# A recurrent layer gated by a mixture of experts on one core: all eight recurrence chunks ahead of the experts instead of six, with the row scatters and the weight splits dealt out anew

## The chip, the cores and the metric

The kernel runs on one core of a Trainium2 chip. The metric is the device time of one execution in microseconds. The engines are TensorE (PE, with its weight loads as PEld), VectorE (DVE), ScalarE (ACT), GpSimd (POOL) and SyncE (SP), which here issues DMAs. Each engine works through its own list of instructions in order; semaphores tie the lists together.

## The reference

```python
xn = layernorm(x)                          # x: (8, 512, 256), 4096 rows
# recurrent half
q = xn @ Wq;  v = xn @ Wv                  # 16 heads of 16
states[t] = sigmoid(beta) * states[t-1] + v[t]      # along the 512 positions
y = layernorm(q * states) * ln_g + ln_b
s = (y * silu(xn @ Wg)) @ Wo
# experts: 8, each row goes to its best two
logits = xn @ router.T
gates = softmax of the two largest logits
h = xn @ w_in[e].T;  a, b = split(h)       # hidden 512
moe = sum over the two of gate * (silu(a) * b @ w_out[e].T) + bias
out = x + s * silu(moe)
```

## The kernel before

The rows are 32 tiles of 128; a chunk is four tiles, one of the 8 sequences of 512 positions. Every matmul operand is kept as two f16 halves, a high and a low one, and each product takes three matmuls (the helper `three`, line 1017). So each value that goes into a matmul is converted on ACT (high half) and then subtracted on DVE (low half).

The program has these stages, written out by hand for each engine.

1. Layer norm of x, transposes, router logits, the choice of two experts (`choose`), the counting of ranks and the places of the rows in the experts' lists (`count`, `place`, in two groups of 16 tiles). `place` ends with an instruction that counts the semaphore `routed`.
2. POOL scatters each tile of rows with its metadata twice (once for each expert) into a list in DRAM, `slots_dram`: 64 indirect DMAs (`scatter`, line 430). The first `SCATTERS_FIRST` = 14 go out as soon as the first group is routed, and then up to `SCATTERS_EACH` = 11 behind each chunk's normalisation.
3. Beside that, the recurrence of the first `EARLY` = 6 chunks (`recur`). For chunk c PE projects v, DVE runs the scan along the positions (L867), multiplies with q (L875, the product), PE transposes the result (L1118), DVE takes the statistics (L887, L894), POOL turns them into a scale and a shift (`rstd`, four small instructions, L392 to L395, called normalisation below), and ACT applies these (L625, `z`). A chunk later PE transposes z back (L1085), ACT scales it by ln_g and ln_b (`affine`, L576), DVE multiplies with the gate (`times_gate`, L910), ACT and DVE split the product (L585, L913), and PE projects it out (`project_out`), to be kept as `s_all` (L594).
4. In each of these six chunks the expert weights of four pieces of 128x1024 words come in through four buffers (`wst`), ACT makes their high half (L589) and DVE their low half (L901, the pieces). SP loads a buffer again when DVE is through with it (`w_lo_ready`).
5. The experts: 39 blocks of 256 or 128 rows of one expert. PE transposes the rows of a block, computes the hidden layer in two halves and the outputs of the block before; ACT and DVE do the silu, the product and the splits in each half (`halves`), DVE the gates (L944), POOL the scatter of the outputs into `y_dram`. These wait for all 64 scatters of the rows, since a block's rows may come from any tile.
6. Behind the last block: the recurrence of chunks 6 and 7 in other buffers (`late_buffers`); the outputs are loaded chunk by chunk, both contributions of a row summed (`sum_y`), on POOL for chunks 1 to 4 (`SUMS_POOL`, line 505) and on DVE for the others, silu on ACT, the product with s on DVE (`finish`), the residual added on POOL for six chunks (`X_POOL`, line 501) and on DVE for two, and the result stored.

The order of work on POOL around the scatters is these lines:

```python
done = SCATTERS_FIRST
scatter(0, done)
for c in range(EARLY):
    if c >= 1:
        pool.wait_ge(z_ready, c)
    rstd(0, y_var, c + 1, y_rstd)
    end = min(done + SCATTERS_EACH, N_SCATTERS)
    scatter(done, end)
    done = end
```

## Time and profile before

| | |
|---|---|
| median of 3 runs | 545.41 us (540.21 to 545.64) |
| profiled execution | 546.16 us, span 544.4 us |
| granted TensorE clock, mean | 0.942 |
| PE busy | 450.0 us (83%) |
| DVE busy | 319.4 us (59%) |
| POOL busy | 271.2 us (50%) |
| ACT busy | 217.0 us (40%) |
| DMA | 63.85 MB, 117 GB/s in the mean |

The busy shares are means over stages with different limits: PE is busy nearly always in the experts' stage and much less ahead of it and behind it. A stage is read from the windows and from each engine's instructions in order of time. The busy times of POOL hold the issue of an indirect DMA, not its transfer. A row of the order of time gives the start, the duration, the engine, the line, the operation, what it writes and reads, how many instructions were merged, and in brackets how long the engine was idle before and for whom.

### The profile page before, as it was taken

The numbers are of one execution on the slowest core, as the hardware profiler recorded it, in microseconds if no ns is written. First come the engines' busy times: TensorE is split into PE (matmuls) and PEld (weight loads), VectorE is DVE, ScalarE is ACT, GpSimd is POOL, SyncE is SP. The second block draws the span as 40 slices with busy tenths as digits, with TensorE's granted clock in tenths as the row PEclk, the third lists the DMA queues.
The fourth block names the chain that finished last, engine by engine and source line by source line (L and its number), as shares of the span: only waits on it lengthen the run. The fifth ranks groups of instructions, "written<-read, shape, count | busy, mean of one in ns | idle before, by whom it ended". The sixth has DMA issues, their size and how long they took to land.

```text
span 544.4 us, 12875 instructions
## 1 busy us (share of the span) xinstructions
PE 450.0 (83%) x3798; PEld 358.0 (66%) x3799; DVE 319.4 (59%) x599; ACT 217.0 (40%) x354; POOL 271.2 (50%) x546
## 2 busy tenths in 40 slices
PE   1866688479679989999999999999999878889522
PEld 1753345246358868888888888888888766656311
DVE  4898799486455535454454554544445433348976
ACT  4863256356563333333233333333333322216450
POOL 4717878787741343434344344343433443335784
PEclk9999798798789999999999999999999998999756
DMA  8802629964523143312212212122121111019644
GB/s 256 285 3 99 223 79 291 323 214 146 203 71 106 50 145 120 116 45 72 58 57 78 58 59 68 47 78 58 58 68 48 61 43 30 12 44 367 246 154 154
DMA packets 40826, 63.85 MB, mean 117 GB/s; under 512 B 4702, under 2 KB 29537, under 8 KB 40801
## 3 DMA queue, kind: packets, MB, share of 16 engines
q1 hardware_dynamic: 32512, 45.41, 26.5%
q0 software_dynamic: 6480, 16.92, 8.8%
q10 hardware_dynamic: 1808, 1.19, 0.7%
q8 instruction: 15, 0.25, 0.2%
q14 instruction: 11, 0.08, 0.1%
HBM read 40.00 MB, written 24.42 MB: 118 GB/s over the span
## 4 chain that ended last, share of the span: by engine, by line
issue 34%; POOL 22%; DMA 17%; PE 12%; DVE 10%; POOLq 2%; ACT 2%; DVEq 0%; SPq 0%; ACTq 0%
DMA y_dram<-rows_raw 15%; POOL slots_dram L430 7%; PE bankC L1017 4%; PE bankB L1017 3%; PE bankA L1017 3%; POOL y_dram L476 2%; POOL stat L394 2%; DMA w_raw<-x_in 2%; DVE w_raw L910 1%; PE bankD L1085 1%; POOL rows_raw L467 1%; POOL spare L459 1%; POOL rows_raw L463 1%; POOL rows_raw L455 1%; POOL spare L474 1%
## 5 line engine op out<-in xcount | busy, mean ns | idle before, releaser
L1017 PE MATMUL bankA<-rows_raw,w_raw 128*128 128x256 f16 (+1 forms) x936 | 104.4, 266 | 3.9 <-DVE rows_raw L924 2.6
L1017 PE MATMUL bankC<-w_raw,rows_raw 128*128 x852 | 100.8, 274 | 4.7 <-issue 4.6
L1017 PE MATMUL bankB<-rows_raw,w_raw 128*128 128x256 f16 (+1 forms) x936 | 104.1, 265 | 0.0
L1017 PEld LDWEIGHTS bankA<-rows_raw,w_raw 128*128 x936 | 87.0, 99 | 16.8 <-issue 5.5
L1017 PEld LDWEIGHTS bankB<-rows_raw,w_raw 128*128 x936 | 87.2, 98 | 10.9 <-issue 0.2
L1017 PEld LDWEIGHTS bankC<-w_raw,rows_raw 128*128 128x128 f16 x852 | 81.7, 98 | 19.0 <-issue 8.1
L430 POOL DMA_INDIRECT slots_dram<-rows_raw,pos_i x64 | 75.9, 1187 | 30.5 <-issue 20.1
L476 POOL DMA_INDIRECT y_dram<-rows_raw x71 | 72.5, 1021 | 30.5 <-issue 30.5
L934 DVE TENSOR_TENSOR rows_raw<-rows_raw 128x512 f16<-128x512 f32 (+1 forms) x78 | 50.3, 644 | 52.4 <-ACT rows_raw L653 52.4
L930 DVE SCALAR_TENSOR_TENSOR rows_raw<-rows_raw,bankA 128x512 f32<-128x512 f32 (+1 forms) x39 | 24.9, 639 | 90.2 <-ACT rows_raw L648 90.2
L648 ACT ACTIVATE rows_raw<-bankA 128x512 f32<-128x512 f32 (+1 forms) x39 | 21.8, 559 | 127.3 <-PE bankA L1017 127.3
L653 ACT ACTIVATE rows_raw<-rows_raw 128x512 f16<-128x512 f32 (+1 forms) x78 | 46.1, 591 | 56.1 <-DVE rows_raw L930 56.1
L474 POOL TENSOR_TENSOR spare<-spare 128x1 f32<-128x1 f32 x39 | 7.5, 193 | 97.7 <-DVE rows_raw L944 97.7
L455 POOL TENSOR_TENSOR rows_raw<-rows_raw,blk_e 128x2 f32<-128x2 f32 x39 | 7.2, 185 | 64.0 <-DMA y_dram<-rows_raw 64.0
L930 DVE SCALAR_TENSOR_TENSOR rows_raw<-rows_raw,bankB 128x512 f32<-128x512 f32 (+1 forms) x39 | 25.0, 640 | 22.5 <-ACT rows_raw L648 22.5
L944 DVE SCALAR_TENSOR_TENSOR rows_raw<-bankC,rows_raw 128x256 f32<-128x256 f32 x71 | 31.4, 480 | 8.2 <-PE bankC L1017 6.9
L1085 PE MATMUL bankD<-ident,work 128*128 128x128 f32 x64 | 13.6, 384 | 27.3 <-ACT work L625 27.3
L648 ACT ACTIVATE rows_raw<-bankB 128x512 f32<-128x512 f32 (+1 forms) x39 | 21.8, 559 | 29.6 <-PE bankB L1017 29.6
L625 ACT ACTIVATE work<-bankD,stat 128x256 f32<-128x256 f32 x32 | 15.4, 562 | 41.9 <-POOL stat L395 41.9
L1085 PEld LDWEIGHTS bankD<-ident,work 128*128 128x128 f32 x64 | 11.0, 199 | 30.6 <-ACT work L625 30.2
L1143 PE MATMUL bankD<-ident,rows_raw 128*128 128x128 f32 x138 | 22.4, 281 | 8.0 <-DMA rows_raw<-slots_dram 7.9
L901 DVE SCALAR_TENSOR_TENSOR w_raw<-work,w_raw 128x1024 f32 (+1 forms) x24 | 27.6, 1211 | 0.0
(175 smaller groups left out, 676.7 us busy)
## 6 DMA issues: line engine op xcount, KB each, us to landing
work<-w_exp_in SPq DMA_DIRECT2D x24, 512.0 KB, 5.6
rows_raw<-slots_dram SPq DMA_DIRECT2D x32, 260.0 KB, 2.7
w_raw<-y_dram SPq DMA_DIRECT2D x8, 1024.0 KB, 13.3
w_raw<-x_in SPq DMA_DIRECT2D x9, 512.0 KB, 4.5
out<-w_raw SPq DMA_DIRECT2D x8, 512.0 KB, 2.9
work<-x_in SPq DMA_DIRECT2D x7, 512.0 KB
slots_dram<-fill SPq DMA_DIRECT2D x9, 260.0 KB, 6.2
y_dram<-rows_raw POOLq DMA_INDIRECT x71, 2.5
```

The costliest lines, as they stand in the source:

```text
L430: pool.indirect_dma_start(out=slots_dram, out_offset=bass.IndirectOffsetOnAxis(slot, 0), in_=row, in_offset=None, bounds_check=SLOTS - 1, ...
L476: pool.indirect_dma_start(out=y_dram, out_offset=bass.IndirectOffsetOnAxis(dest[i][:, s:s + 1], 0), in_=ys[i][:, s, :], in_offset=None, bo ...
L625: last = act.activation(z[:, j, :], bankD[:, j // 2, j % 2 * D:j % 2 * D + D], ACT.Identity, bias=stat[0][:, 2, j:j + 1], scale=stat[0][:, ...
L648: act.activation(sil[j][:, :, 0:n], AB[j][:, :, 0:n], ACT.Silu, scale=1.0 / WSCALE).then_inc(sil_ready, 1)
L653: act.activation(g_hi[i][:, 2 * j:2 * j + 2, 0:n], g32[j][:, :, 0:n], ACT.Copy)\
L901: dve.scalar_tensor_tensor(w_lo[:, piece], wst[:, i % STAGES, :], WSCALE, w_hi[:, piece], ALU.mult, ALU.subtract).then_inc(w_lo_ready, 1)
L930: dve.scalar_tensor_tensor(g32[j][:, :, 0:n], sil[j][:, :, 0:n], 1.0 / WSCALE, AB[j][:, :, BLOCK:BLOCK + n], ALU.mult, ALU.mult).then_inc( ...
L934: dve.tensor_tensor(g_lo[i][:, 2 * j:2 * j + 2, 0:n], g32[j][:, :, 0:n], g_hi[i][:, 2 * j:2 * j + 2, 0:n], ALU.subtract).then_inc(g_split, 1)
L944: last = dve.scalar_tensor_tensor(ys[i][:, s, :], bankC[:, i, s * D:s * D + D], gate_c[i][:, s:s + 1], half_bias, ALU.mult, ALU.add)
L1017: last = pe.matmul(out_ap, lhsT, rhs, start=(n == 0), stop=(n == len(todo) - 1))
L1085: last = pe.transpose(bankD[:, m, j * P:j * P + P], z[:, j, m * P:m * P + P], ident32[:, :])
L1143: last = pe.transpose(slots_ps_of(b, i)[:, k, s * P:s * P + P], slot_in[i][:, s, k * P:k * P + P], ident32[:, :])
```

## The change

- All eight chunks of the recurrence run ahead of the experts, in the same buffers (`late_buffers` goes). The expert weights still come with the first six chunks, which are now named `W_CHUNKS`. What remains of the last chunk (its scaling, gate, split and output projection) goes between the first two expert blocks on ACT, DVE and PE (`first_blocks`).
- On DVE the pieces of chunk c - 1 stand behind the scan of chunk c and ahead of its product, where the pieces of chunk c stood behind its statistics.
- POOL starts no scatter until both groups are routed. Then 4 go ahead of the first normalisation and 9 behind each one, until the 64 are out behind the seventh.
- In the tail DVE does all eight sums, products and additions of the residual; POOL has nothing left there.

```diff
-EARLY = CH - 2
+W_CHUNKS = CH - 2
-X_POOL = 6
-SUMS_POOL = (1, 2, 3, 4)
-SCATTERS_FIRST = 14
-SCATTERS_EACH = 11
+SCATTERS_FIRST = 4
+SCATTERS_EACH = 9
...
 # SP: before the loads of the residual, and the stores
-                        sp.wait_ge(p_lo_ready, KD * (EARLY - 1))
+                        sp.wait_ge(o_ps, CH)
...
-                if c < X_POOL:
-                    sp.wait_ge(pool_added, c + 1)
-                else:
-                    sp.wait_ge(dve_added, c + 1 - X_POOL)
+                sp.wait_ge(dve_added, c + 1)
...
 # POOL
+            pool.wait_ge(routed, GROUPS)
             done = SCATTERS_FIRST
             scatter(0, done)
-            for c in range(EARLY):
+            for c in range(CH):
...
-            for c in range(EARLY, CH):
-                pool.wait_ge(z_ready, c)
-                rstd(0, y_var, c + 1, y_rstd)
-                if c == EARLY:
-                    for early in SUMS_POOL:
-                        sum_y(early)
-            for c in range(X_POOL):
-                add_x(c)
...
 # ACT
-            repeat(act, 1, EARLY - 1, 1, recur)
-            recur(EARLY - 1, last_early=True)
+            repeat(act, 1, W_CHUNKS, 1, recur)
+            recur(CH - 2, convert=False)
+            recur(CH - 1, convert=False, last=True)
             act.dma_start(half_bias, bias).then_inc(bias_loaded, 16)
-            halves(0, 0, 0)
+            half(0, 0, 0, 0)
+            affine(CH)
+            half(0, 0, 1, 0)
+            split_p(CH)
+            high_slots(1, 1, True)
...
-            halves(1, 1, 1)
+            half(1, 1, 0, 1)
+            keep_s(CH)
+            high_slots(2, 0, False)
+            half(1, 1, 1, 1)
...
 # DVE, in recur(c): the pieces between scan and product
+                for i in range(PIECES if convert else 0):
+                    dve.wait_ge(w_hi_ready, (c - 1) * PIECES + (i + 1))
+                    piece = bass.ds(((c - 1) * PIECES + i) * PIECE, PIECE)
...
-                for i in range(PIECES if convert else 0):
-                    dve.wait_ge(w_hi_ready, c * PIECES + (i + 1))
...
 # DVE, the tail
-            recur(EARLY, False, late_buffers)
             sum_y(0)
-            finish(0)
-            recur(CH - 1, False, late_buffers)
...
+            for c in range(CH):
+                if c + 1 < CH:
+                    sum_y(c + 1)
                 finish(c)
+                if c >= 1:
+                    add_x(c - 1)
+            add_x(CH - 1)
...
 # PE
+            def first_blocks():
+
+                transpose_slots(0, 0, True)
+                pe.wait_ge(w_lo_ready, W_CHUNKS * PIECES)
+                off = weights_at(0)
+                pe.wait_ge(slot_lo_ready, 1)
+                hidden(0, 0, 0, off, True)
+                transpose_z(CH)
+                hidden(0, 0, 1, off, True)
+                pe.wait_ge(w_ready, KD * CH)
+                transpose_slots(1, 1, True)
+                off = weights_at(1)
+                pe.wait_ge(slot_lo_ready, 2)
+                hidden(1, 1, 0, off, False)
+                project_out(CH)
+                transpose_slots(2, 0, False)
+                hidden(1, 1, 1, off, False)
+                outputs(0, 0, weights_at(0), True)
```

POOL's instructions from the first scatter on. The program of before: `L430` is a scatter, `L392` to `L395` are the normalisation of a chunk.

```order
L430 DMA slots_dram<-rows_raw,pos_i 35072x260 [waits routed]
L430 DMA slots_dram<-rows_raw,pos_i 35072x260 x13
L392 TENSOR_SCALAR stat<-mv 128x4 [waits y_var]
L393 TENSOR_SCALAR stat<-mv 128x4
L394 TENSOR_TENSOR stat<-stat,neg_half 128x4 [waits pool_step]
L395 TENSOR_TENSOR stat<-stat 128x4 [waits pool_step]
L430 DMA slots_dram<-rows_raw,pos_i 35072x260 x11
L392 TENSOR_SCALAR stat<-mv 128x4 [waits y_var,z_ready]
```

The changed program at the same place; `L424` is a scatter there, `L386` to `L389` the normalisation.

```order
L424 DMA slots_dram<-rows_raw,pos_i 35072x260 [waits routed]
L424 DMA slots_dram<-rows_raw,pos_i 35072x260 x3
L386 TENSOR_SCALAR stat<-mv 128x4 [waits y_var]
L387 TENSOR_SCALAR stat<-mv 128x4
L388 TENSOR_TENSOR stat<-stat,neg_half 128x4 [waits pool_step]
L389 TENSOR_TENSOR stat<-stat 128x4 [waits pool_step]
L424 DMA slots_dram<-rows_raw,pos_i 35072x260 x9
L386 TENSOR_SCALAR stat<-mv 128x4 [waits y_var,z_ready]
```

Four scatters stand ahead of the first normalisation instead of 14, and nine between two instead of 11; the wait on `routed` is now for both groups.

DVE in chunk 1, before: two scans, the product, the gate, the split, the statistics; behind them come the lists of blocks and the four pieces (`L901`).

```order
L867 SCALAR_TENSOR_TENSOR work<-cols,bankA 128x512 [waits yt_ps,v_ps]
L867 SCALAR_TENSOR_TENSOR work<-cols,bankA 128x512
L875 SCALAR_TENSOR_TENSOR work<-bankB,work 128x1024 [waits states_ready,q_ps]
L910 TENSOR_TENSOR work<-work 128x512 [waits gate_ready,w_ready]
L910 TENSOR_TENSOR work<-work 128x512 [waits w_ready]
L913 TENSOR_TENSOR work<-work 128x512 [waits p_hi_ready] x2
L887 BN_STATS bn<-bankD 128x6 [waits y_var,yt_ps]
```

The same in the changed program:

```order
L840 SCALAR_TENSOR_TENSOR work<-cols,bankA 128x512 [waits yt_ps,v_ps]
L840 SCALAR_TENSOR_TENSOR work<-cols,bankA 128x512
L849 SCALAR_TENSOR_TENSOR w_raw<-work,w_raw 128x1024 [waits w_hi_ready] x4
L853 SCALAR_TENSOR_TENSOR work<-bankB,work 128x1024 [waits states_ready,q_ps]
L884 TENSOR_TENSOR work<-work 128x512 [waits gate_ready,w_ready]
L884 TENSOR_TENSOR work<-work 128x512 [waits w_ready]
L890 TENSOR_TENSOR work<-work 128x512 [waits p_hi_ready] x2
L866 BN_STATS bn<-bankD 128x6 [waits y_var,yt_ps]
```

The four pieces (`L849`) now stand between the scans and the product.

DVE at the first two expert blocks in the changed program: `L905` is the low half of a block's rows, `L911` and `L915` the product and the low half of a half block, `L884` and `L890` the last chunk's gate and split.

```order
L905 TENSOR_TENSOR rows_raw<-bankB,rows_raw 128x512 [waits slot_hi_ready,rows_scattered]
L911 SCALAR_TENSOR_TENSOR rows_raw<-rows_raw,bankA 128x512 [waits sil_ready]
L915 TENSOR_TENSOR rows_raw<-rows_raw 128x512 [waits g_hi_ready]
L884 TENSOR_TENSOR work<-work 128x512 [waits gate_ready,w_ready]
L884 TENSOR_TENSOR work<-work 128x512 [waits w_ready]
L911 SCALAR_TENSOR_TENSOR rows_raw<-rows_raw,bankB 128x512 [waits sil_ready]
L915 TENSOR_TENSOR rows_raw<-rows_raw 128x512 [waits g_hi_ready]
L890 TENSOR_TENSOR work<-work 128x512 [waits p_hi_ready] x2
L905 TENSOR_TENSOR rows_raw<-bankD,rows_raw 128x512 [waits slot_hi_ready]
```

Before, the low half of block 1's rows stood between the two halves of block 0, and nothing of a chunk did.

## Rows read from the trace of the kernel before

**Rows 1.** Windows: stretch, its length, busy time of each engine, clock, DMA share, GB/s.

```profile
core 0: us, PE busy (x) PEld busy (x) DVE busy (x) ACT busy (x) POOL busy (x), PEclk, DMA share, GB/s
...
80.00:136.00 56.00, 41.52 (x224) 25.55 (x225) 42.54 (x70) 30.91 (x42) 44.94 (x41) 0.88 0.73 236
...
200.00:460.00 260.00, 250.51 (x2300) 218.42 (x2298) 124.27 (x214) 86.92 (x155) 104.61 (x308) 0.99 0.22 65
```

**Rows 2.** The page's costliest groups: the scatters; busy, mean ns, idle before.

```profile
L430 POOL DMA_INDIRECT slots_dram<-rows_raw,pos_i x64 | 75.9, 1187 | 30.5 <-issue 20.1
```

**Rows 3.** POOL in order of time, from the first scatter to the last normalisation ahead.

```profile
40.31 1.23 POOL L430 DMA_INDIRECT slots_dram<-rows_raw,pos_i  x1 [10.11 <-DVE rows_raw L769]
...
80.63 5.46 POOL L430 DMA_INDIRECT slots_dram<-rows_raw,pos_i  x1 [0.54 <-issue]
...
100.13 0.97 POOL L430 DMA_INDIRECT slots_dram<-rows_raw,pos_i  x1 [0.30 <-issue]
101.17 0.24 POOL L392 TENSOR_SCALAR stat<-mv 128x4 f32<-128x4 f32 x1
...
102.91 0.20 POOL L395 TENSOR_TENSOR stat<-stat 128x4 f32<-128x4 f32 x1
103.65 1.10 POOL L430 DMA_INDIRECT slots_dram<-rows_raw,pos_i  x1 [0.54 <-issue]
...
147.36 1.08 POOL L430 DMA_INDIRECT slots_dram<-rows_raw,pos_i  x1 [0.30 <-issue]
151.05 1.04 POOL L392 TENSOR_SCALAR stat<-mv 128x4 f32<-128x4 f32 x1 [2.60 <-DVE mv L894]
...
155.24 0.21 POOL L395 TENSOR_TENSOR stat<-stat 128x4 f32<-128x4 f32 x1
```

**Rows 4.** DVE in order of time: routing's end, pieces, statistics, product.

```profile
55.28 0.34 DVE L769 TENSOR_SCALAR rows_raw<-w_raw 128x16 f32<-128x16 f32 x1
...
80.50 4.61 DVE L901 SCALAR_TENSOR_TENSOR w_raw<-work,w_raw 128x1024 f16<-128x1024 f32 x4
...
113.38 0.28 DVE L894 BATCH_NORM_AGGREGATE mv<-bn 128x2 f32<-128x6 f32 x3
...
120.52 1.23 DVE L875 SCALAR_TENSOR_TENSOR work<-bankB,work 128x1024 f32<-128x1024 f32 x1
...
150.80 4.60 DVE L901 SCALAR_TENSOR_TENSOR w_raw<-work,w_raw 128x1024 f32 x4
```

**Rows 5.** PE in order of time: first matmuls of block 0 and of block 1.

```profile
156.40 4.46 PE L1017 MATMUL bankA<-rows_raw,w_raw 128*128 128x256 f16 x24 [2.19 <-DVE rows_raw L924]
...
164.34 2.79 PE L1017 MATMUL bankA<-rows_raw,w_raw 128*128 128x256 f16 x24 [0.42 <-DVE rows_raw L924]
```

**Rows 6.** ACT in order of time: a chunk's scaling and split, and block 0.

```profile
125.28 1.44 ACT L576 ACTIVATE work<-bankD,cols 128x512 f32<-128x512 f32 x2 [1.24 <-PE bankD L1085]
126.81 1.30 ACT L585 ACTIVATE work<-work 128x512 f16<-128x512 f32 x2
...
160.89 0.60 ACT L648 ACTIVATE rows_raw<-bankA 128x512 f32<-128x512 f32 x1 [2.56 <-PE bankA L1017]
...
162.78 0.58 ACT L637 ACTIVATE rows_raw<-bankD 128x512 f16<-128x512 f32 x1
```

**Rows 7.** The chain that ended last: an output projection, and a product on DVE.

```profile
496.29 2.62 PE bankC L1017 x24
...
528.98 1.14 DVE w_raw L980
```

**Rows 8.** The tail: DVE's last gate and last addition.

```profile
483.39 0.48 DVE L944 SCALAR_TENSOR_TENSOR rows_raw<-bankC,rows_raw 128x256 f32<-128x256 f32 x1 [1.29 <-PE bankC L1017]
...
538.89 1.21 DVE L992 TENSOR_TENSOR w_raw<-w_raw 128x1024 f32<-128x1024 f32 x1
```

**Rows 9.** SP's loads of the expert outputs, their landing, and a window among them.

```profile
488.51 12.82 SPq L355 DMA_DIRECT2D w_raw<-y_dram  x8
...
DMA to landing us min/median/max: 5.4/13.3/14.9
...
504.00:506.00 2.00, 1.84 (x13) 1.17 (x11) 2.00 (x2) 0.63 (x1) 2.00 (x1) 1.00 1.05 386
```

More of the change, by code:

```diff
@@ L596, in keep_s, with recur @@
                                scale=1.0 / WSCALE).then_inc(s_ready, 1)
-            def silu_moe(*chunks):
-                for c in chunks:
-                    if c in SUMS_POOL:
-                        act.wait_ge(pool_sum, SUMS_POOL.index(c) + 1)
-                    else:
-                        act.wait_ge(moe_sum, c + 1 - sum(p < c for p in SUMS_POOL))
-                    act.activation(res[c], res[c], ACT.Silu).then_inc(moe_silu, 1)
-            def recur(c, convert=True, between=(), buffers=early_buffers, last_early=False):
+            def recur(c, convert=True, last=False):
                 later = not isinstance(c, int) or c >= 1
                 if later:
-                    affine(c, buffers)
-                    split_p(c, buffers)
+                    affine(c)
+                    split_p(c)
                 act.wait_ge(g_ps, c + 1)
@@ L616, in recur @@
                     convert_w(c, i)
-                silu_moe(*between)
-                if last_early:
+                if last:
                     act.wait_ge(rows_scattered, 16 * N_SCATTERS)
@@ L638, in high_slots @@
                    .then_inc(slot_hi_ready, 1)
-            def halves(b, i, before, last=False):
-                n = units(b) * P
-                for j in range(2):
-                    if j == 1 and not last:
-                        high_slots(b + 1, 1 - i, before == 0)
-                    act.wait_ge(h_ps, b * 2 + j + 1)
-                    if before >= 1:
-                        act.wait_ge(g_ready, b * 2 - 1 + j)
-                    act.activation(sil[j][:, :, 0:n], AB[j][:, :, 0:n], ACT.Silu,
-                                   scale=1.0 / WSCALE).then_inc(sil_ready, 1)
-                    act.wait_ge(g_ready, b * 2 + j + 1)
-                    if before >= 2:
-                        act.wait_ge(y_ps, b - 1)
-                    act.activation(g_hi[i][:, 2 * j:2 * j + 2, 0:n], g32[j][:, :, 0:n], ACT.Copy)\
-                       .then_inc(g_hi_ready, 1)
@@ L656, in _, with half @@
[L656 to L659 removed]
+            def half(b, i, j, before):
+                n = units(b) * P
+                act.wait_ge(h_ps, b * 2 + j + 1)
+                if before >= 1:
+                    act.wait_ge(g_ready, b * 2 - 1 + j)
+                act.activation(sil[j][:, :, 0:n], AB[j][:, :, 0:n], ACT.Silu,
+                               scale=1.0 / WSCALE).then_inc(sil_ready, 1)
+                act.wait_ge(g_ready, b * 2 + j + 1)
+                if before >= 2:
+                    act.wait_ge(y_ps, b - 1)
+                act.activation(g_hi[i][:, 2 * j:2 * j + 2, 0:n], g32[j][:, :, 0:n], ACT.Copy)\
+                   .then_inc(g_hi_ready, 1)
@@ new lines, in halves @@
+            def halves(b, i, before, last=False):
+                half(b, i, 0, before)
+                if not last:
+                    high_slots(b + 1, 1 - i, before == 0)
+                half(b, i, 1, before)
+            repeat(act, 1, W_CHUNKS, 1, recur)
+            recur(CH - 2, convert=False)
+            recur(CH - 1, convert=False, last=True)
+            act.dma_start(half_bias, bias).then_inc(bias_loaded, 16)
+            half(0, 0, 0, 0)
+            affine(CH)
+            half(0, 0, 1, 0)
@@ L955, in _ @@
             low_slots(0, 0)
-            halves(0, 0)
+            half(0, 0, 0)
+            times_gate(CH)
+            half(0, 0, 1)
+            low_p(CH)
+            low_slots(1, 1)
             halves(1, 1)
```

121 lines of the change are left out of this document (42 added, 79 removed).

## The prediction

> **What bounds the kernel now.** I read the windows by stage first, then the chain that ended last, then each engine's order of time around the change. The run of expert blocks is TensorE's own: between 200 and 460 us PE is busy for 250.5 of 260 us [rows 1]. Nothing of this change touches it, so what counts is when that stage begins and what follows it. Ahead of it, between 80 and 136 us, PE is busy for 41.5 of 56 us while POOL is busy for 44.9 [rows 1], and POOL's instructions stand shoulder to shoulder: 64 indirect scatters with a mean of 1.19 us, and between them only an "issue" gap [rows 2, 3]. The first scatter starts at 40.31, having waited for the routing of the first half of the rows, and the last one, at 147.36, ends 1.08 later, at 148.44. In this stretch POOL never waits for DVE; the first wait is at 151.05. So the early stage is bound by the length of POOL's queue. The first expert matmul starts at 156.40 [rows 5], 8.0 us behind the last scatter's end: the landing, the load of the first slots and their transposes and split. Behind the experts, DVE ends its last block at 483.39 + 0.48 = 483.87 [rows 8], and the span ends at 544.4: a tail of 60.5 us that holds two chunks of the recurrence and the sum over the experts.
>
> **The sum, part by part.** All times are of the profiled execution, whose span is 544.4 and whose time is 546.16, that is 1.8 more; the median of the three runs is 545.41. A difference in the span is added to that median.
>
> First, the scatters start later. They now wait for both halves of the routing. The last instruction of the second half starts on DVE at 55.28 and takes 0.34 [rows 4], so the first scatter moves from 40.31 to 55.6. What POOL does in between is nothing.
>
> Second, the queue of POOL gets longer. A scatter with nothing beside it takes 0.97 to 0.98 us, and 0.30 us of issue lie between two [rows 3]: 1.27 or 1.28 each, 81.2 us for 64 of them less the last gap. A turn to the normalisation of a chunk (four small instructions, the first at 101.17, the last ending at 103.11) reaches from the end of a scatter at 101.10 to the next one's start at 103.65, 2.55 us, of which 0.30 are counted already: 2.25 each [rows 3]. Before there are five such turns ahead of the last scatter: 11.3. The stretch from 40.31 to 148.44 is 108.1, so 108.1 - 81.2 - 11.3 = 15.6 us are excess. The rows say where it lies: where DVE splits four pieces of the expert weights. The scatter that starts at 80.63 takes 5.46 us beside the four pieces at 80.50 (4.61), and the normalisation that starts at 151.05 takes until 155.45, 4.4 us for what takes 1.94 at 101.17, beside the four pieces at 150.80 [rows 3, 4]. Five runs of pieces met POOL ahead of the last scatter, so 3.1 us each. This takes all of the excess for theirs; the row of the normalisation gives 2.5, that of the scatter 4.5.
>
> In the changed kernel the last six scatters are issued behind the seventh normalisation, so there are seven turns (15.8), and all six runs of pieces lie ahead of the last scatter (6 x 3.1 = 18.7). The last scatter then ends at 55.6 + 81.2 + 15.8 + 18.7 = 171.3. With 2.5 a run it is 167.6, with 4.5 it is 179.6; I keep 3.1, since it comes from the whole stretch.
>
> This needs POOL never to wait for a chunk. The chain of a chunk, from the end of its normalisation at 103.11 to the next statistics on DVE (the row at 113.38 ends at 113.66), is 10.6 us [rows 3, 4]. Nine scatters with their gaps take 11.8, and with the pieces more. So nine still cover the chain, by one to four us. That is also why moving the pieces, the scan first and then the pieces and the product, is costed at nothing: from the statistics' end at 113.66 to the product's end at 121.75 DVE works through pieces, scan and product in 8.1 us [rows 4], all while it waits for the next normalisation, and in the other order they are as long. If that cover were gone, each cycle would be longer by what comes behind the scan instead of ahead of it: 8.1 - 4.6 - 1.2 = 2.3 us.
>
> A rule of the Trainium skill speaks about this contention (SBUF — State Buffer, Who interferes with whom): a DVE instruction with two inputs in SBUF holds only the read interface that it shares with GpSimd, while the generation of descriptors is inferred there to need the write interface, so it should not be stalled. The pieces are of that kind. By it the 18.7 would be about nothing, and the last scatter would end at 152.6. The scatter of 5.46 us speaks against it, and it is the first rival below.
>
> Third, the experts start later by the same amount as the last scatter: 171.3 - 148.44 = 22.9 us, at 179.3. The chunk that is normalised last isn't later than that: the seventh normalisation ends 8.0 us ahead of the last scatter's end (six scatters and the turn to them), at 163.3, the chunk's statistics are there 10.6 us later, at 173.9, and POOL has normalised them 1.94 later, at 175.8; the first expert matmul stands at 179.3.
>
> Fourth, the rest of the eighth chunk now goes between the first two blocks. Before, the second block's matmuls start 7.9 us behind the first's (164.34 - 156.40) [rows 5]. Now the transposes of block 1's slots wait for the last chunk's scaling on ACT, and ACT's half of block 0 stands ahead of that. The cold first half of the block takes 4.5 on PE, ACT's half of it 1.9 (160.89 to 162.78), the scaling 1.44: 7.8, and with a hand-over or two 8.0, about when PE is free of the block's second half [rows 5, 6]. Behind it ACT has another half (1.9), the split of the product (1.3) and that of the slots (0.6), and DVE the low half of it (0.7 as an estimate from ACT's 0.6) [rows 6], 4.5 in all; with half a microsecond for the transposes ahead of them PE starts block 1 some 13.0 us behind block 0: 5.1 more than before. Then come the 24 matmuls of the output projection, 2.62 for the group on the row at 496.29 [rows 7]. Sum 7.7. The lower end is 2.6, if ACT's and DVE's part hides, the upper one 10, if the transposes and both DVE parts lie in a row with it.
>
> Fifth, the tail. Without the recurrence it is: 4.64 us from 483.87 to the first load of the expert outputs at 488.51 (the last scatter has to land), unchanged, then 5.4, the shortest landing of the eight, for the first [rows 9]. DVE then has 8 sums, 8 products and 8 additions of 128x1024, at 1.14 us each with POOL idle [rows 7]: 27.4, plus 1.7 of waiting near the start, since the loads come in one MB each 2.7 us at 386 GB/s [rows 9]. That is 29.1. From DVE's end at 540.10 to the end of the span 4.3 are left for the last store [rows 8]. Sum 4.6 + 5.4 + 29.1 + 4.3 = 43.4. The stores of 4.2 MB now start while the loads of 8.4 MB run; if they take their share from them, the last chunk's load lands some 2.5 us behind DVE's need. I take 44.5, so the tail gives 16.0 us back (14.6 to 17.1).
>
> The moved POOL work costs nothing by itself: DVE does it in 1.14 us each and it is in the 24. No queue is passed by a DMA except that the residual loads of SP wait for the output projection of the eighth chunk, among block 1, and nobody needs them before the tail.
>
> **Sum:** +22.9 + 7.7 - 16.0 = +14.6 us; the span is 559.0, the time 545.41 + 14.6 = 560.0.
>
> **Rivals.** (a) The excess goes. If the pieces, now behind the scan, cost the scatters nothing, the last scatter ends at 55.6 + 81.2 + 15.8 = 152.6, the shift is 4.2 instead of 22.9, and the sum is 4.2 + 7.7 - 16.0 = -4.1: 541.3; with the insertions among the first blocks hidden too, 536.2. This is the case on the other side: its place is POOL between 55 and 170 us, its price 3.1 us a run of pieces, and it decides the sign below 0.7 us a run ((16.0 - 7.7 - 4.2) / 6). For it speaks only that new neighbours stand beside the pieces; against it the 4.4 us normalisation, which the pieces will now meet more often, as the turn of POOL comes about when the scan has ended. I give it 0.12.
> (b) The weights come late. A piece's buffer is free only when DVE has split it, now behind the next scan, and ACT, which converts the next chunk's pieces, stands in front of the normalisation of that chunk. If ACT has to wait in each of five cycles for as long as the scan now stands ahead, that adds 5 x 2.3 = 11.5 us: 571.5. Against it: POOL's queue is longer than the chunk's chain by one to four us in each cycle, and these hide that much of it. 0.12.
> (c) The change doesn't shorten the tail as said: the loads, not DVE, set its pace, with the stores among them. 12.6 MB at 386 GB/s are 32.6 us, 4.6 + 2 + 32.6 + 1 = 40, which is below DVE's sum; so it adds little, and stays in the range.
>
> **Numbers.** My forecast, the early stage longer by POOL's queue, gets 0.76, rival (a) 0.12, rival (b) 0.12. A change within 1% (5.4 us) can't be told from none here, the three runs lie 5.4 us apart. From (a), 0.05 go to faster by over 1% (the insertions hidden too) and 0.07 to within 1%; from the forecast's low end (last scatter at 165, insertions at 2.6, tail at 43.4: 16.6 + 2.6 - 17.1 = +2.1) 0.03 go to within 1% as well. That leaves 0.85 for slower. The range leaves out half of (a) and the far end of (b): 547 to 570.
>
> **What would show it.** In the changed profile: the first scatter at 55.6; DVE's statistics done before POOL asks, that is no wait of POOL for mv from the third chunk on; the last scatter near 171 and the first expert matmul near 179; the second block's 13 us behind the first's; and from DVE's last block to the end about 44 us with DVE nearly always busy. The prediction is wrong if POOL's scatters, with fewer in a group, take clearly less than 1.45 us each with all that lies between, or if the chain of a chunk takes over from them.

## The result, and the profile after

The changed kernel takes 557.76 us (median of 10 runs, 554.94 to 560.14) and the kernel before, beside it, 544.19 (10 runs, 540.21 to 546.55). The ratio is 1.026, with a 95% interval of 1.022 to 1.030: slower, by 13.6 us. The profiled execution of the changed kernel took 556.29 us, with a span of 554.5. The spans differ by 10.1 only, since the profiled execution of before lay 2.0 above its median and this one 1.5 below; positions below are from the profiled ones.

POOL in the changed kernel, in order of time (start, us, what, and in brackets idle time and its releaser). It answers to [rows 3].

```profile
56.17 1.24 POOL L424 DMA_INDIRECT slots_dram<-rows_raw,pos_i  x1 [26.34 <-DVE rows_raw L742]
...
61.31 0.62 POOL L386 TENSOR_SCALAR stat<-mv 128x4 f32<-128x4 f32 x1
61.99 1.06 POOL L387 TENSOR_SCALAR stat<-mv 128x4 f32<-128x4 f32 x1
63.14 1.87 POOL L388 TENSOR_TENSOR stat<-stat,neg_half 128x4 f32<-128x4 f32 x1
...
84.32 0.97 POOL L424 DMA_INDIRECT slots_dram<-rows_raw,pos_i  x1 [0.30 <-issue]
85.59 1.77 POOL L424 DMA_INDIRECT slots_dram<-rows_raw,pos_i  x1 [0.30 <-issue]
87.67 1.97 POOL L424 DMA_INDIRECT slots_dram<-rows_raw,pos_i  x1 [0.30 <-issue]
89.94 0.97 POOL L424 DMA_INDIRECT slots_dram<-rows_raw,pos_i  x1 [0.30 <-issue]
91.21 1.29 POOL L424 DMA_INDIRECT slots_dram<-rows_raw,pos_i  x1 [0.31 <-issue]
...
95.56 0.24 POOL L386 TENSOR_SCALAR stat<-mv 128x4 f32<-128x4 f32 x1 [1.67 <-DVE mv L873]
...
169.40 1.08 POOL L424 DMA_INDIRECT slots_dram<-rows_raw,pos_i  x1 [0.31 <-issue]
```

The first scatter starts at 56.17 behind 26.34 us of waiting, and the last ends at 170.48 (55.6 and 171.3 had been forecast). Of the 114.3 us between, 81.2 are scatters undisturbed, 15.8 the seven turns, 1.7 the one wait for DVE's statistics at 95.56, and 15.7 are excess. Read instruction by instruction (the duration of each on POOL less that of its like with nothing beside it), some 12.4 of these stand beside the pieces, 2.1 for each of the six runs, and 2.7 beside the gate and the split of a chunk (`L884` and `L890`), which also read two inputs from SBUF. The two scatters at 85.59 and 87.67 stand beside this run of pieces on DVE, and the ones just ahead and behind, at 0.97, don't; the gate is what the scatter at 91.21 meets:

```profile
85.31 4.61 DVE L849 SCALAR_TENSOR_TENSOR w_raw<-work,w_raw 128x1024 f32 x4
...
90.97 1.28 DVE L884 TENSOR_TENSOR work<-work 128x512 f32<-128x512 f32 x2
```

PE at the first two blocks, in the same columns, answers to [rows 5].

```profile
175.58 0.66 PE L1113 MATMUL bankB<-ident,rows_raw 128*128 128x128 f32 x4 [2.91 <-DMA rows_raw<-slots_dram]
177.86 5.30 PE L989 MATMUL bankA<-rows_raw,w_raw 128*128 128x256 f16 x24 [1.62 <-DVE rows_raw L905]
...
183.90 2.78 PE L989 MATMUL bankB<-rows_raw,w_raw 128*128 128x256 f16 x24
186.57 0.66 PE L1113 MATMUL bankD<-ident,rows_raw 128*128 128x128 f32 x4
191.37 5.30 PE L989 MATMUL bankA<-rows_raw,w_raw 128*128 128x256 f16 x24 [4.14 <-DVE rows_raw L905]
```

The transposes at 175.58 waited for the slots, so the scatters set the start: 177.86 instead of 156.40, 21.5 later. Block 1 starts 13.5 behind block 0, and ahead of it PE waited 4.14 for DVE's low half of the rows. The order on ACT there (`L549` scaling, `L609` and `L614` block 0, `L558` the chunk's split, `L601` the split of block 1's rows) shows why:

```profile
185.09 1.43 ACT L549 ACTIVATE work<-bankD,cols 128x512 f32<-128x512 f32 x2
...
188.07 0.63 ACT L614 ACTIVATE rows_raw<-rows_raw 128x512 f16<-128x512 f32 x1 [0.75 <-DVE rows_raw L911]
188.61 1.13 ACT L558 ACTIVATE work<-work 128x512 f16<-128x512 f32 x2
189.65 0.57 ACT L601 ACTIVATE rows_raw<-bankD 128x512 f16<-128x512 f32 x1
```

The tail on DVE answers to [rows 8], the loads to [rows 9].

```profile
512.04 0.48 DVE L925 SCALAR_TENSOR_TENSOR rows_raw<-bankC,rows_raw 128x256 f32<-128x256 f32 x1 [1.41 <-PE bankC L989]
521.44 1.23 DVE L958 TENSOR_TENSOR w_raw<-w_raw 128x1024 f32<-128x1024 f32 x1 [8.91 <-DMA w_raw<-y_dram]
524.09 1.22 DVE L958 TENSOR_TENSOR w_raw<-w_raw 128x1024 f32<-128x1024 f32 x1 [1.43 <-DMA w_raw<-y_dram]
...
526.78 1.22 DVE L958 TENSOR_TENSOR w_raw<-w_raw 128x1024 f32<-128x1024 f32 x1 [0.33 <-DMA w_raw<-y_dram]
...
549.49 1.22 DVE L971 TENSOR_TENSOR w_raw<-w_raw 128x1024 f32<-128x1024 f32 x1
```

SP's loads and stores there:

```profile
515.84 12.53 SPq L352 DMA_DIRECT2D w_raw<-y_dram  x8
530.30 20.82 SPq L355 DMA_DIRECT2D out<-w_raw  x8
```

The blocks end at 512.52 instead of 483.87, 28.65 later; from there to the end of the span it takes 42.0 instead of 60.5. DVE waits for the first three loads and for nothing afterwards. It does the sums in `L958`, the products in `L964` and the additions of the residual in `L971`. So the balance is +28.65 - 18.5 = +10.1.

### The profile page after: what moved, and what is told of

It reads as the page before. It is cut to its first block, busy times and chain, and to the rows that moved or that the text cites. A ratio compares the mean times of both kernels' runs of the same rounds, so it can differ in the third digit from the quotient of the medians.

```text
span 554.5 us, 12931 instructions
## 1 busy us (share of the span) xinstructions
PE 448.4 (81%) x3798; PEld 356.8 (64%) x3799; DVE 318.2 (57%) x609; ACT 218.6 (39%) x355; POOL 238.5 (43%) x536
## 4 chain that ended last, share of the span: by engine, by line
issue 37%; DMA 23%; POOL 18%; DVE 12%; SPq 2%; PE 2%; POOLq 2%; ACT 2%; DVEq 0%; ACTq 0%
DMA y_dram<-rows_raw 17%; POOL slots_dram L424 3%; POOL y_dram L471 2%; DMA work<-w_exp_in 2%; DMA w_raw<-y_dram 2%; DMA w_raw<-x_in 2%; POOL spare L454 1%; POOL rows_raw L450 1%; POOL spare L469 1%; POOL rows_raw L462 1%; POOL rows_raw L458 1%; DVE w_raw L964 1%; PE bankC L989 1%; DVE w_raw L849 1%; POOL rows_raw L455 1%
## 5 line engine op out<-in xcount | busy, mean ns | idle before, releaser
L989 PE MATMUL bankA<-rows_raw,w_raw 128*128 128x256 f16 (+1 forms) x936 | 108.2, 271 | 7.3 <-DVE rows_raw L905 5.8
L989 PEld LDWEIGHTS bankA<-rows_raw,w_raw 128*128 x936 | 88.6, 100 | 22.1 <-issue 9.3
L424 POOL DMA_INDIRECT slots_dram<-rows_raw,pos_i x64 | 71.8, 1122 | 46.5 <-DVE rows_raw L742 26.3
L911 DVE SCALAR_TENSOR_TENSOR rows_raw<-rows_raw,bankA 128x512 f32<-128x512 f32 (+1 forms) x39 | 25.0, 640 | 96.5 <-ACT rows_raw L609 96.5
L915 DVE TENSOR_TENSOR rows_raw<-rows_raw 128x512 f16<-128x512 f32 (+1 forms) x78 | 50.3, 644 | 52.4 <-ACT rows_raw L614 52.4
L609 ACT ACTIVATE rows_raw<-bankA 128x512 f32<-128x512 f32 (+1 forms) x39 | 21.8, 559 | 133.3 <-PE bankA L989 133.3
L614 ACT ACTIVATE rows_raw<-rows_raw 128x512 f16<-128x512 f32 (+1 forms) x78 | 46.1, 592 | 56.2 <-DVE rows_raw L911 56.2
L911 DVE SCALAR_TENSOR_TENSOR rows_raw<-rows_raw,bankB 128x512 f32<-128x512 f32 (+1 forms) x39 | 24.9, 640 | 21.0 <-ACT rows_raw L609 20.9
L609 ACT ACTIVATE rows_raw<-bankB 128x512 f32<-128x512 f32 (+1 forms) x39 | 21.8, 559 | 28.1 <-PE bankB L989 28.1
L849 DVE SCALAR_TENSOR_TENSOR w_raw<-work,w_raw 128x1024 f32 (+1 forms) x24 | 28.0, 1216 | 1.5 <-ACT w_raw L562 1.5
L589 ACT ACTIVATE work<-bankD,stat 128x256 f32<-128x256 f32 x32 | 15.4, 562 | 28.1 <-POOL stat L389 28.1
L562 ACT ACTIVATE w_raw<-work 128x1024 f32 (+1 forms) x24 | 24.0, 1049 | 6.0 <-DMA work<-w_exp_in 6.0
L905 DVE TENSOR_TENSOR rows_raw<-bankD,rows_raw 128x512 f16<-128x512 f32 (+1 forms) x38 | 24.1, 635 | 2.4 <-ACT rows_raw L601 2.4
```

The lines of the kernel that those rows point to most:

```text
L424: pool.indirect_dma_start(out=slots_dram, out_offset=bass.IndirectOffsetOnAxis(slot, 0), in_=row, in_offset=None, bounds_check=SLOTS - 1, ...
L562: act.activation(w_hi[:, bass.ds((c * PIECES + i) * PIECE, PIECE)], wst[:, i % STAGES, :], ACT.Copy, scale=WSCALE).then_inc(w_hi_ready, 1)
L609: act.activation(sil[j][:, :, 0:n], AB[j][:, :, 0:n], ACT.Silu, scale=1.0 / WSCALE).then_inc(sil_ready, 1)
L614: act.activation(g_hi[i][:, 2 * j:2 * j + 2, 0:n], g32[j][:, :, 0:n], ACT.Copy)\
L849: dve.scalar_tensor_tensor(w_lo[:, piece], wst[:, i % STAGES, :], WSCALE, w_hi[:, piece], ALU.mult, ALU.subtract).then_inc(w_lo_ready, 1)
L905: dve.tensor_tensor(xT[i][:, KD:2 * KD, 0:n], slots_ps_of(b, i)[:, :, 0:n], xT[i][:, 0:KD, 0:n], ALU.subtract).then_inc(slot_lo_ready, 1)
```

## The experiments

Each was timed against runs of the kernel before on the same chip; those ratios have 95% intervals. What is said to be gained on the changed kernel is a difference of medians from different chips, good to a microsecond or two (the kernel before has medians of 544.2 to 545.6 in the four sets of runs). "The experts' stage" is the time from the first expert matmul to DVE's last gate: 327.5 us in the kernel before, 334.7 in the changed one. Positions are of one profiled execution each.

**1. The late start taken away** (from the changed kernel)

```diff
-SCATTERS_FIRST = 4
+SCATTERS_FIRST = 14
-            pool.wait_ge(routed, GROUPS)
```

> The changed kernel, but the scatters start as before: no wait for the second routing group, 14 scatters ahead of the first normalisation, 9 behind each. My theory (POOL's queue sets each chunk's cycle, 9 scatters and a turn): the head start of 16 us shortens POOL's queue at its end, not the cycles of the chunks; each normalisation comes only some 2.4 us sooner than in the changed kernel, the last two cycles fall to the chunk's own chain of 12.6 us, and the experts start 4 to 5 us sooner: about 553. Rival (the late start by itself costs its 15.3 us): the experts start 15 us sooner, about 543.

547.14 us (543.99 to 548.73), ratio 1.003 [1.000, 1.006]: 10.6 below the changed kernel. Neither number expected came: it lies between the 553 of the theory and the 543 of the rival. POOL at the end of the scatters:

```profile
151.05 1.27 POOL L424 DMA_INDIRECT slots_dram<-rows_raw,pos_i  x1 [0.30 <-issue]
156.27 0.24 POOL L386 TENSOR_SCALAR stat<-mv 128x4 f32<-128x4 f32 x1 [3.95 <-DVE mv L872]
...
168.42 0.23 POOL L386 TENSOR_SCALAR stat<-mv 128x4 f32<-128x4 f32 x1 [10.21 <-DVE mv L872]
```

The last scatter ends at 152.3, 18 us earlier, and POOL then waits for the chunks. PE:

```profile
171.60 2.79 PE L988 MATMUL bankA<-rows_raw,w_raw 128*128 128x256 f16 x24 [1.62 <-DVE rows_raw L904]
...
182.56 4.46 PE L988 MATMUL bankA<-rows_raw,w_raw 128*128 128x256 f16 x24 [4.11 <-DVE rows_raw L904]
```

The experts start only 6.3 us earlier, because now the eighth chunk is the late one. That is the mechanism of the theory, and the rival's 15 didn't come. What the theory left out is another 3.4 gained by the end of the blocks (502.89 instead of 512.52): the first 24 matmuls take 2.79 us instead of 5.30, and those of block 1 take 4.46 instead of 5.30. The granted clock is 1.00 in the 7 us from 171 here and 0.56 in the 7 us from 177 in the changed kernel, where PE had waited 2.91 us for the slots just before; here it went from the chunk's projection straight into the transposes.

**2. The chain of a chunk alone** (from the changed kernel)

```diff
-SCATTERS_FIRST = 4
-SCATTERS_EACH = 9
+SCATTERS_FIRST = 15
+SCATTERS_EACH = 7
-            pool.wait_ge(routed, GROUPS)
```

> The changed kernel with 15 scatters as soon as the first group is routed and 7 behind each normalisation, so that the head start is spent on shorter cycles. My theory: cycles of 7 x 1.27 + 2.25 + 2.6 = 13.7 us instead of 16, the last scatter at about 154 and the first expert matmul at about 163 instead of 178: about 543. Rival (the chunk's chain and the weights' way through SP, ACT and DVE set the cycle at 15 to 16 us whatever POOL has to do): no gain beyond that of 9 each, about 552.

545.87 us (543.43 to 548.90), ratio 1.003 [0.999, 1.006]; 543 had been expected, and 552 by the rival. The first expert matmul is at 168.44, where 163 was expected, 3.2 ahead of experiment 1, and the time is the same within what the intervals allow. POOL waited 8.2 us for the statistics at 92.84 and 1.7 at 107.47, so the chain had taken over there; its last scatter ended at 160.8 against 152.3, late enough for PE to wait for the slots again and to run its first 24 matmuls in 4.85 us instead of 2.79. Seven is too few in one place and too late in another.

**3. The late start alone** (from the kernel before; 4 scatters first, 12 each, so that the last lies ahead of the sixth normalisation)

```diff
-SCATTERS_FIRST = 14
-SCATTERS_EACH = 11
+SCATTERS_FIRST = 4
+SCATTERS_EACH = 12
+            pool.wait_ge(routed, GROUPS)
```

> The kernel before with only the late start: it waits for both routing groups, 4 scatters ahead of the first normalisation and 12 behind each of the next five. My theory: the last scatter ends at 55.6 + 81.2 + 11.3 + 15 = 163 instead of 148.4, and all behind it moves with it: 544.2 + 14.7 = 559. Rival (the slack in the early stage swallows part of it): under 552.

561.93 us (561.09 to 563.02), ratio 1.030 [1.028, 1.033], some 2 to 3 above the 559 expected. The first scatter starts at 56.28, the last ends at 163.8, the first expert matmul is at 171.75:

```profile
171.75 5.30 PE L1018 MATMUL bankA<-rows_raw,w_raw 128*128 128x256 f16 x24 [1.62 <-DVE rows_raw L925]
```

15.35 us later than in [rows 5], and the time is 16.3 longer. With the rest of the kernel as it was, the wait alone costs at least as much as the whole change does (13.6; the intervals touch).

**4. Without the rest of the eighth chunk** (from the changed kernel)

```diff
-            affine(CH)
             half(0, 0, 1, 0)
-            split_p(CH)
             high_slots(1, 1, True)
...
-            keep_s(CH)
...
-            times_gate(CH)
             half(0, 0, 1)
-            low_p(CH)
...
-                transpose_z(CH)
...
-                project_out(CH)
```

> The changed kernel without what is left of the eighth chunk behind its normalisation: no transposes, scaling, gate, split, output projection and copy of s for chunk 7 among the first blocks, so its s isn't computed. My theory: block 1 starts 7.9 us behind block 0 instead of 13.5, and the 2.6 us of the projection go: 557.8 - 7.7 to 8.2 = 550. Rival (the wait hides in later slack of the blocks): within 3 us of 557.8.

554.28 us (551.90 to 557.69), ratio 1.017 [1.012, 1.022]: 3.5 below the changed kernel, less than half of what was expected, and the rival's "within 3 us" isn't excluded by a difference of four runs from ten. In the profiled execution block 0 itself starts 1.2 later (179.03 instead of 177.86), ahead of anything that the edit touches. Block 1 still stands 10.2 behind block 0:

```profile
179.03 4.09 PE L984 MATMUL bankA<-rows_raw,w_raw 128*128 128x256 f16 x24 [1.62 <-DVE rows_raw L902]
...
189.21 4.12 PE L984 MATMUL bankA<-rows_raw,w_raw 128*128 128x256 f16 x24 [3.04 <-DVE rows_raw L902]
```

ACT's split of block 1's rows, at 187.66, comes behind both halves of block 0 (the last of these starts at 187.12), and PE's transposes of these rows behind its second half too, as the rewritten lists have it. So of the 5.6 us between 7.9 and 13.5, 2.3 stay without the chunk, and the order of the lists is what is left to explain them; the order was not put back by itself. The chunk's own work is at most 3.3, and 1.2 of these are the first group, 4.09 here and 5.30 there.

**5. The place of the pieces** (from the changed kernel: back behind the statistics)

```diff
-                for i in range(PIECES if convert else 0):   # between scan and product
-                    dve.wait_ge(w_hi_ready, (c - 1) * PIECES + (i + 1))
...
+                for i in range(PIECES if convert else 0):   # behind the statistics
+                    dve.wait_ge(w_hi_ready, c * PIECES + (i + 1))
```

> The changed kernel with the pieces back in their old place, those of chunk c behind the statistics of chunk c. My theory (costed at nothing): POOL's queue has the same work, the runs of pieces now meet scatters instead of the normalisation; 557.8 within 3 us. Rival (the new place is what delays the weights and makes ACT wait): the windows in which ACT waits for w_exp go and the experts start 3 to 6 us sooner, 553 or less.

557.95 us (555.07 to 559.43), ratio 1.022 [1.016, 1.028]. The place is worth nothing that can be told, as expected. The excess only looks different: one scatter of 4.87 us at 84.24 where the changed kernel has 1.77 and 1.97, and elsewhere again 1.95 to 1.98; the last ends at 172.4.

**6. The pieces made tiny** (from the changed kernel; PE reads the high half where it read the low one)

```diff
-                    piece = bass.ds(((c - 1) * PIECES + i) * PIECE, PIECE)
+                    piece = bass.ds(((c - 1) * PIECES + i) * PIECE, 8)
...
 # PE, in hidden and in outputs
-                                     lambda k: w_lo[:, bass.ds(off + (k * 2 * HID + col), P)],
+                                     lambda k: w_hi[:, bass.ds(off + (k * 2 * HID + col), P)],
...
```

> The changed kernel with each piece cut from 1024 to 8 columns on DVE; the low halves of the expert weights are left out, the experts read the high half in their place, so PE has the same work. My theory (the excess of POOL's queue comes from the runs of pieces, 2.6 to 3.1 us each): what is left of the 15.7 us of excess is 3 to 4 us, the last scatter ends at about 157 to 158 instead of 170.5, and the time is about 545. Rival (the excess is DMA traffic, or lies at the turns): the last scatter stays within 3 us of 170, 555 or more.

544.08 us (541.47 to 547.24), ratio 1.000 [0.997, 1.003]: 13.7 below the changed kernel. No scatter takes more than 1.5 us. The last ends at 162.3, not at the 157 to 158 expected, because POOL now waits for a chunk:

```profile
117.59 1.38 POOL L424 DMA_INDIRECT slots_dram<-rows_raw,pos_i  x1 [0.31 <-issue]
123.70 0.24 POOL L386 TENSOR_SCALAR stat<-mv 128x4 f32<-128x4 f32 x1 [4.74 <-DVE mv L873]
```

Behind that wait stands ACT's wait of 4.43 us for a weight load from DRAM at 107.04. What is left of the excess is 3.2 us, nearly all of it beside the gate and the split, so the pieces are what the rest came from.

The 13.7 us are not all the contention. The experts start 7.7 sooner (170.14 instead of 177.86), and the experts' stage is 4.2 shorter, 330.5 instead of 334.7. In that stage PE is busy for 310.3 us instead of 318.8 with as many matmuls, and its idle time put down to "issue" falls from 6.5 to 0.2; the program has 780 instructions fewer, 20 for each block. So PE's work is not quite the same, as this experiment took it to be: reading the high half twice makes the blocks themselves shorter. How it does so isn't shown. The pieces beside POOL's queue are worth the 7.7 at the start of the experts here, with the chunk's chain taking the rest.

**7. What in a piece stalls POOL** (from the changed kernel)

```diff
+                if convert:
+                    dve.wait_ge(q_ps, c + 1)
...
-                    dve.scalar_tensor_tensor(w_lo[:, piece], wst[:, i % STAGES, :], WSCALE, w_hi[:, piece],
-                                             ALU.mult, ALU.subtract).then_inc(w_lo_ready, 1)
+                    dve.scalar_tensor_tensor(w_lo[:, piece], wst[:, i % STAGES, :], 0.0,
+                                             bankB[:, :, :].rearrange("p a b -> p (a b)"),
+                                             ALU.mult, ALU.mult).then_inc(w_lo_ready, 1)
```

> The changed kernel with pieces of the same size whose second input is a PSUM bank instead of the high half in SBUF (the low halves become zero, and the wait for q stands ahead of the pieces). If two SBUF inputs are what stalls POOL (the shared read interface), no scatter and no normalisation is stretched beside them: last scatter at 157 to 158, about 545 as with tiny pieces. If any long DVE instruction stalls POOL, it stays at 170 and 557.

The pieces on DVE:

```profile
83.93 4.59 DVE L851 SCALAR_TENSOR_TENSOR w_raw<-work,bankB 128x1024 f32 x4
```

POOL beside them:

```profile
84.83 0.97 POOL L424 DMA_INDIRECT slots_dram<-rows_raw,pos_i  x1 [0.30 <-issue]
86.11 0.97 POOL L424 DMA_INDIRECT slots_dram<-rows_raw,pos_i  x1 [0.30 <-issue]
87.39 0.97 POOL L424 DMA_INDIRECT slots_dram<-rows_raw,pos_i  x1 [0.30 <-issue]
...
111.61 0.23 POOL L386 TENSOR_SCALAR stat<-mv 128x4 f32<-128x4 f32 x1 [3.66 <-DVE mv L876]
```

The pieces are as long and write as much, but read one input from PSUM. Beside all six runs of them no scatter is longer than 0.98 (1.10 for the first behind a normalisation, as everywhere), and the one normalisation that they meet isn't stretched. In the same trace the scatters at 68.90 and 124.42 still take 1.35 and 1.41 beside the gate, whose two inputs are both in SBUF. The second input in SBUF is what stalls POOL. The time, 555.43 us (554.37 to 557.83), ratio 1.018 [1.013, 1.023], missed the 545: the pieces now stand behind PE's product q, DVE waited for it (3.11 us at 101.30), so each chunk's statistics came later and POOL waited for them, 14.5 us in five places. The last scatter ended at 170.2. An edit that removes the contention and lengthens the chain of the chunk buys nothing here.

**8. Block 1's rows ahead of the chunk's split** (from experiment 1)

```diff
             half(0, 0, 1, 0)
-            split_p(CH)
             high_slots(1, 1, True)
+            split_p(CH)
...
             half(0, 0, 1)
-            low_p(CH)
             low_slots(1, 1)
+            low_p(CH)
```

> The kernel with the early scatters (14 at once, 9 behind each normalisation, 547.1 us) in which the split of block 1's rows goes ahead of the split of the eighth chunk's product, on ACT and on DVE. My theory of the first blocks (PE waits for ACT's and DVE's list in its order): block 1 starts 1.1 + 1.3 = 2.4 us sooner, 8.6 instead of 11.0 us behind block 0, and the projection still isn't late; 544.7. Rival (the blocks' later slack takes it): no change.

541.70 us (539.31 to 546.20), ratio 0.996 [0.993, 0.999]; experiment 1 has 1.003 [1.000, 1.006]. That is 3.0 below the 544.7 expected, although block 1 starts 9.8 us behind block 0 instead of 11.0, and not 8.6 as expected. The span is 2.6 shorter, but 1.0 of this is that block 0 starts sooner (170.65 instead of 171.60), ahead of the swapped lines; the experts' stage is 1.5 shorter, 329.8 instead of 331.3. The intervals don't overlap, so the gain stands; its size lies between these 1.5 us and the 5.4 between the medians.

**9. POOL adds three residuals in the tail** (from the changed kernel; chunks 0, 2 and 4)

```diff
+ADDS_POOL = (0, 2, 4)
...
+            for c in ADDS_POOL:
+                pool.wait_ge(gated, c + 1)
+                pool.tensor_tensor(res[c], res[c], x_of(c), ALU.add).then_inc(pool_added, 1)
```

> The changed kernel with the residual of chunks 0, 2 and 4 added on POOL again instead of DVE. My theory (the tail is bound by DVE at 1.14 us an instruction and just behind it by the DMAs, and DVE's instructions on SBUF alone are stretched beside POOL's): three instructions fewer on DVE, 3.4 us, are given back by stretched ones; within 2 us of the changed kernel, 557.8. Rival (moving it all to VectorE costs its 3.4 us): 554.5.

559.88 us (556.16 to 560.78), ratio 1.027 [1.019, 1.035]. The time can't be told from that of the changed kernel (1.026), but the tail can: it takes 45.0 us instead of 42.0. POOL's second addition:

```profile
535.11 3.25 POOL L498 TENSOR_TENSOR w_raw<-w_raw,work 128x1024 f32<-128x1024 f32 x1 [4.57 <-DVE w_raw L974]
```

DVE beside it:

```profile
534.96 1.21 DVE L981 TENSOR_TENSOR w_raw<-w_raw,work 128x1024 f32<-128x1024 f32 x1
536.09 3.35 DVE L968 TENSOR_TENSOR w_raw<-w_raw 128x1024 f32<-128x1024 f32 x1
539.37 1.21 DVE L974 TENSOR_TENSOR w_raw<-w_raw,xs_raw 128x1024 f32<-128x1024 f32 x1
```

Each addition given to POOL saves DVE 1.14 us and stretches its neighbour from 1.21 to 3.35, a loss of 1.0. That DVE adds the residuals is a right part of this change. The sums, which POOL had too, were not given back to it in any run.

**10. The same from experiment 8**

> As early14_low_first (541.7), with the residual of chunks 0, 2 and 4 added on POOL. My theory: no gain, 541 to 543. Rival (DVE's 3.4 us): 538.5.

547.08 us (544.03 to 548.08), ratio 1.004 [1.001, 1.008], against 0.996 [0.993, 0.999] without POOL's additions: slower again, outside the 541 to 543 expected. POOL's three additions take 2.33, 3.25 and 3.25 as in experiment 9, and the tail takes 45.3 us instead of 42.4. Why the medians differ by 5.4 us and not by 3 stays open.

**11. Eight scatters for each chunk** (from experiment 8)

```diff
-SCATTERS_EACH = 9
+SCATTERS_EACH = 8
```

> As early14_low_first (541.7), with 8 scatters behind each normalisation instead of 9. My theory: six cycles of 1.27 us less on POOL where POOL bounds them, three at most since the chunk's chain takes over in the others, while the last scatters move behind the seventh normalisation: the experts start 2 to 4 us sooner, 539. Rival (as with 7 each: what the start gains the blocks lose): 542.

538.80 us (536.83 to 541.43), ratio 0.989 [0.986, 0.993]: the 539 expected, and faster than both kernels, by 1.1% than the one before.

```profile
154.01 0.97 POOL L424 DMA_INDIRECT slots_dram<-rows_raw,pos_i  x1 [0.31 <-issue]
161.74 0.23 POOL L386 TENSOR_SCALAR stat<-mv 128x4 f32<-128x4 f32 x1 [6.76 <-DVE mv L872]
```

PE:

```profile
164.92 2.79 PE L988 MATMUL bankA<-rows_raw,w_raw 128*128 128x256 f16 x24 [1.62 <-DVE rows_raw L904]
...
174.69 2.79 PE L988 MATMUL bankA<-rows_raw,w_raw 128*128 128x256 f16 x24 [2.91 <-DVE rows_raw L904]
```

With eight, the chunks get through sooner and the last scatter, ending at 155.0, is still early enough for the first block's slots not to be waited for. The experts start 5.7 us sooner than in experiment 8, where 2 to 4 had been expected. The granted clock is 1.00 over 160 to 190, so both first groups take 2.79.

## Why the prediction was right, step by step

The forecast was slower, by POOL's queue ahead of the experts, and that is what happened: 557.8 against 560.0. By its steps:

- **Start of the scatters**: 55.6 forecast, 56.17 measured. Experiment 3 shows the cause by itself: 16.3 us on the kernel before.
- **POOL's queue**: the last scatter ends 0.8 earlier than forecast, but terms were off against each other, so the closeness is partly luck. The excess is 15.7 us and not 18.7, and POOL did wait for the statistics, 1.7 us at 95.56, where the prediction had "never". Together with the 0.6 of the start they leave -0.8. The excess per run was too high for a reason: the prediction gave all of the 15.6 us before to the pieces. In the kernel before some 12.1 stand beside the five runs (4.4 of them in the one scatter of 5.46), and 2.2 beside the gate and the split, so a run was 2.4 there and is 2.1 in the changed kernel. The cover of one to four us that the prediction gave the chunk's chain was read from a chunk with nothing else on DVE; in the cycle that ends at 95.56, DVE first works for 7.9 us through the lists of blocks (75.18 to 83.06), and the statistics come late.
- **The pieces' place at nothing**: right (experiment 5).
- **The contention with the pieces**: right in kind; its size was 12.4 us where 18.7 stood, with another 2.7 from the gate and the split. The rule of the Trainium skill that was weighed against it (SBUF — State Buffer, Who interferes with whom) infers that an instruction of DVE which holds the shared read interface alone doesn't stall the generation of descriptors. By it the changed kernel would have taken about 541. Experiment 7 goes against that inference for this scatter: with two inputs in SBUF beside it 1.8 to 2.0 us and more, with one in PSUM 0.97. Whether it is the generation of the descriptors that is held, or the reading of the rows' places from `pos_i` in SBUF, the traces don't tell. Rival (a) fell with the excess, which stayed.
- **The start of the experts**: 177.86 instead of 179.3, the 8.0 us between last scatter and first matmul being 7.4.
- **The insertion among the first blocks**: 13.0 us between the blocks forecast, 13.5 measured. The whole stage from first expert matmul to last gate grew from 327.5 to 334.7, 7.2 us where 7.7 stood. The reason given was only partly right. The forecast put all of the 5.1 us to the chunk's work; experiment 4 shows that 2.3 stay with nothing of the chunk there, as block 1's rows come behind both halves of block 0. And two terms that the forecast didn't have cancel: block 1's first group takes 5.30 us where it took 2.79 [rows 5], 2.5 more, while PE waits for the slots of later blocks for 4.3 us in the whole stage instead of 7.9, 3.6 less. With 5.6 for the gap and 2.8 for the projection that is 7.3; that the forecast's 7.7 came so near is luck in part.
- **The tail**: 42.0 instead of 44.5; the sum without an allowance for the stores had been 43.4. From the end of the blocks to the first load it took 3.3 instead of 4.6, the rest, 5.6 + 29.3 + 3.8, is as summed. The DMA engines were full in the window 536 to 540 (the last three numbers: clock, DMA share, GB/s), DVE never waited, and the extra 1.1 for the stores was not needed.

```profile
536.00:540.00 4.00, 0.00 (x0) 0.00 (x0) 4.00 (x4) 1.06 (x1) 0.00 (x0) 0.50 1.05 384
```

The tail gave 18.5 where 16.0 stood. That, the start of the experts (21.5 later instead of 22.9) and the blocks (7.2 instead of 7.7) make the span's growth 10.1 instead of 14.6, and it is chance that the medians, which lie 13.6 apart, are nearer the forecast than the profiled executions are.

Rival (b), the weights late, was touched only: ACT waited 6.0 us for weights in all, 4.7 of it in one cycle:

```profile
109.03 1.06 ACT L562 ACTIVATE w_raw<-work 128x1024 f32 x1 [1.83 <-DMA work<-w_exp_in]
...
116.02 1.91 ACT L589 ACTIVATE work<-bankD,stat 128x256 f32<-128x256 f32 x4
```

ACT's application of the scale and the shift (`L589`) could start at 116.02, 0.2 us behind the end of POOL's normalisation, 115.84, which had itself met the pieces. The queue of POOL hid it.

What the prediction did not see is how near the chunk's chain lay behind POOL's queue. Experiments 1, 2, 6 and 7 each shortened the queue and each found the chain next: taking the late start away gives 10.6 us here, where adding it to the kernel before costs 16.3.

## What to carry to other kernels

When an engine is bound by the length of its queue, count the queue from start to end (first issue, pieces undisturbed, turns, excess) and look up what its neighbours do during the excess; then count the next chain in the same way before promising the gain of an edit. A wait for all of the data in front of a queue that is already the bound is paid in full (in experiment 3 the experts start 15.35 us later and the time is 16.3 longer). When work is inserted between two blocks, put what feeds the next block ahead of what has no reader soon, on each engine's list separately.

## What the runs showed of the hardware

- Beside DVE instructions of 128x1024 that read two inputs from SBUF an indirect scatter on GpSimd takes up to 2.0 us instead of 0.97, and in some positions lasts for nearly all of a run of four (4.87 at 84.24 in experiment 5, 5.46 in [rows 3]); beside the 128x512 ones of gate and split it mostly takes 1.2 to 1.4 (2.03 at 91.83 in experiment 4). With one input from PSUM it stays at 0.97 (experiment 7). Small arithmetic on GpSimd is held up too: 1.87 at 63.14 and 2.06 at 112.76 for the row `L388` that takes 1.04 otherwise.
- In the other direction one addition of 128x1024 on GpSimd (535.11 to 538.36 in experiment 9) holds the DVE addition that starts beside it at 536.09 until it is done, 3.35 instead of 1.21 us.
- A short idle time of PE ahead of a stage can cost more than itself. Behind 2.91 us of waiting for slots the first 24 matmuls ran in 5.30 us, at a granted clock of 0.56 over 177 to 184, that is mostly at 1.2 GHz; without that wait they ran in 2.79, at 1.00 (experiment 1). The cost doesn't follow from the length of the wait alone: behind 3.42 us they took 4.85 (experiment 2) and behind 3.49 us 4.09 (experiment 4), and block 1's group took 4.46 in experiment 8 and 2.79 in experiment 11, both behind 2.91 us of waiting for DVE.
